# Attention kernel: two matmuls a head in 65 columns with a GpSimd add, four buffers for the probability pair, and another order of work

### What does this kernel compute?

```python
q, k, v = heads(x @ Wq + bq), heads(x @ Wk + bk), heads(x @ Wv + bv)
scores = einsum('bhqd,bhkd->bhqk', q, k) / sqrt(32)
scores = where(adj[:, None] == 0, -inf, scores)
out = einsum('bhqk,bhkd->bhqd', softmax(scores), v)
out = out.transpose(0, 2, 1, 3).reshape(b, s, 512) @ Wo + bo
x = layernorm(x + out)          # (x - mean) / sqrt(var + 1e-5), no scale or shift
```

### What does the change do?

The attention of a unit is computed by eight matmuls: for each head the high probabilities by [V low, V high, 16] in 65 columns, then the low probabilities by [V high, 16] in 33 columns, added to the upper ones. The V-low and V-high products are now beside each other in PSUM; VectorE scales both (256 columns a unit instead of 128) into attn_parts, and GpSimd adds the halves into attn. p_pair has four buffers instead of two. The high part of attn is made after the exponentials of its slot, its low part after the bank's and one slot later, its transpose one slot later, and the next mask in slot 4 instead of 7. At the end the last attention unit comes before the output projection of batch 0 instead of behind it.

```diff
-        p_pair = [sb(f"p_pair{i}", [P, 2 * HW], F16) for i in range(2)]
+        p_pair = [sb(f"p_pair{i}", [P, 2 * HW], F16) for i in range(NT)]
+        attn_parts = [sb(f"attn_parts{i}", [P, HC, 2 * DH], F32) for i in range(2)]
@@ sync
-                    if s in (1, 4) and at_least(g, 1):
-                        turn_attn(g - 1, s // 4)
+                    if s in (2, 5) and at_least(g, 1):
+                        turn_attn(g - 1, s // 5)
@@ gpsimd
+            def attn_sum(g, s):
+                b, c = s // KC, s % KC
+                pool.wait_ge(norm_done, unit(g, s) + 1)
+                if c == 0 and at_least(g, 1):
+                    pool.wait_ge(a_lo_done, batch(g - 1, b) + 1)
+                pool.tensor_tensor(attn[b][:, c * P:(c + 1) * P].rearrange("p (h d) -> p h d", h=HC),
+                                   attn_parts[s % 2][:, :, V_LO:V_LO + DH], attn_parts[s % 2][:, :, V_HI:V_HI + DH],
+                                   ALU.add).then_inc(attn_done, 1)
             def group(g, par, k):
                 for s in range(SLOTS):
+                    before, slot = back(g, s, LAG + 1)
+                    if exists(before):
+                        attn_sum(before, slot)
@@ scalar
-                act.wait_ge(norm_done, unit(g, KC * (b + 1)))
+                act.wait_ge(attn_done, unit(g, KC * (b + 1)))
-                before, slot = back(g, s, 2)
+                before, slot = back(g, s, NT)
-                    if s in (0, 4) and at_least(g, 1):
-                        high_part_attn(g - 1, s // 4)
                     ...
                     exponentials(g, s)
                     high_part_probs(g, s)
+                    if s in (0, 4) and at_least(g, 1):
+                        high_part_attn(g - 1, s // 4)
@@ vector, head_norm
-                dve.tensor_tensor(attn[b][:, c * P:(c + 1) * P].rearrange("p (h d) -> p h d", h=HC),
-                                  av_view[s % 2][:, :, 0:DH],
-                                  inv_sum[s % 2][:].unsqueeze(2).to_broadcast([P, HC, DH]),
+                wait(dve, attn_done, u - 1)
+                dve.tensor_tensor(attn_parts[s % 2][:], av_view[s % 2][:, :, 0:2 * DH],
+                                  inv_sum[s % 2][:].unsqueeze(2).to_broadcast([P, HC, 2 * DH]),
                                   ALU.mult).then_inc(norm_done, 1)
@@ vector, group
-                    if s in (1, 4) and at_least(g, 1):
-                        low_part_attn(g - 1, s // 4)
                     if s > 0 and TASKS[s - 1][0] != Y and has_next(g):
                         low_part_bank(g + 1, *TASKS[s - 1], nxt)
+                    if s in (2, 5) and at_least(g, 1):
+                        low_part_attn(g - 1, s // 5)
                     ...
-                    if s == 7 and has_next(g):
+                    if s == 4 and has_next(g):
                         make_mask(g + 1, nxt, k + par)
@@ tensor, attend
-                    o = av_view[s % 2][:, j, 0:AC]
-                    mm(o, pT[s % NT][:, j], v_parts[par][:, b, h, V_HI:VC], True, False)
-                    mm(o, pT[s % NT][:, HC + j], v_parts[par][:, b, h, V_HI:VC], False, False)
-                    ins = mm(o[:, 0:DH], pT[s % NT][:, j], v_parts[par][:, b, h, V_LO:V_LO + DH], False, True)
+                    mm(av_view[s % 2][:, j, 0:VC], pT[s % NT][:, j], v_parts[par][:, b, h, 0:VC], True, False)
+                    ins = mm(av_view[s % 2][:, j, V_HI:VC], pT[s % NT][:, HC + j], v_parts[par][:, b, h, V_HI:VC],
+                             False, True)
@@ tensor, end
             attend(LAST, SLOTS - 2, LAST % 2)
+            attend(LAST, SLOTS - 1, LAST % 2)
 
             y_bank(LAST, 0)
-            attend(LAST, SLOTS - 1, LAST % 2)
```

More of the change, by code:

```diff
@@ L40, in build_program @@
     VC = 2 * DH + 1
-    AC = DH + 1
-    AS = DH + 2
     VS = 2 * DH + 2
@@ L175, in build_program @@
         b_out_ps = av_ps[1]
-        av_view = [a[:, 0:HC * AS].rearrange("p (h c) -> p h c", h=HC) for a in av_ps]
+        av_view = [a[:, 0:HC * VS].rearrange("p (h c) -> p h c", h=HC) for a in av_ps]
         xT_loaded = sem("xT_loaded")
@@ L217, in build_program @@
         moments_done = sem("moments_done")
+        attn_done = sem("attn_done")
         res_made = sem("res_made")
@@ L257, in turn_probs @@
                 sp.sem_inc(sync_goes, 1)
-                sp.dma_start_transpose(pT[s % NT][:], p_pair[s % 2][:]).then_inc(p_turned[s % NT], 16)
+                sp.dma_start_transpose(pT[s % NT][:], p_pair[s % NT][:]).then_inc(p_turned[s % NT], 16)
             def turn_attn(g, b):
@@ L362, in _ @@
             all_groups(pool, group)
+            attn_sum(LAST, SLOTS - 4)
             normalize(LAST - 1, 1)
+            for s in range(SLOTS - 3, SLOTS):
+                attn_sum(LAST, s)
             normalize(LAST, 0)
@@ L417, in high_part_probs @@
                 act.wait_ge(exp_done, unit(g, s) + 1)
-                before, slot = back(g, s, 2)
+                before, slot = back(g, s, NT)
                 if exists(before):
                     act.wait_ge(p_turned[slot % NT], 16 * turn_round(before, slot))
-                act.activation(p_pair[s % 2][:, 0:HW], probs[s % 2][:], ACT.Copy, scale=P_UP).then_inc(p_hi_done, 1)
+                act.activation(p_pair[s % NT][:, 0:HW], probs[s % 2][:], ACT.Copy, scale=P_UP).then_inc(p_hi_done, 1)
             def group(g, par, k):
@@ L483, in low_part_probs @@
                 dve.wait_ge(p_hi_done, unit(g, s) + 1)
-                dve.scalar_tensor_tensor(out=p_pair[s % 2][:, HW:2 * HW], in0=probs[s % 2][:], scalar=P_UP,
-                                         in1=p_pair[s % 2][:, 0:HW], op0=ALU.mult,
+                dve.scalar_tensor_tensor(out=p_pair[s % NT][:, HW:2 * HW], in0=probs[s % 2][:], scalar=P_UP,
+                                         in1=p_pair[s % NT][:, 0:HW], op0=ALU.mult,
                                          op1=ALU.subtract).then_inc(p_lo_done, 1)
@@ L503, in head_norm @@
                 u = unit(g, s)
-                b, c = s // KC, s % KC
                 dve.wait_ge(av_done, u + 1)
-                dve.reciprocal(inv_sum[s % 2][:], av_view[s % 2][:, :, DH]).then_inc(inv_done, 1)
+                dve.reciprocal(inv_sum[s % 2][:], av_view[s % 2][:, :, V_ONE]).then_inc(inv_done, 1)
                 dve.wait_ge(inv_done, u + 1)
-                if c == 0 and at_least(g, 1):
-                    dve.wait_ge(a_lo_done, batch(g - 1, b) + 1)
-                dve.tensor_tensor(attn[b][:, c * P:(c + 1) * P].rearrange("p (h d) -> p h d", h=HC),
-                                  av_view[s % 2][:, :, 0:DH],
-                                  inv_sum[s % 2][:].unsqueeze(2).to_broadcast([P, HC, DH]),
+                wait(dve, attn_done, u - 1)
+                dve.tensor_tensor(attn_parts[s % 2][:], av_view[s % 2][:, :, 0:2 * DH],
+                                  inv_sum[s % 2][:].unsqueeze(2).to_broadcast([P, HC, 2 * DH]),
                                   ALU.mult).then_inc(norm_done, 1)
```

### What did one profiled run look like?

One profiled execution on the slowest core, in us unless ns is written; L12 is line 12 of the kernel. 1 busy time (PEld: TensorE's weight loads), 2 busy tenths in 40 slices (PEclk: granted clock), 3 DMA queues, 4 the chain that ended last, 5 costly groups with the idle time before them and its releaser, 6 DMA issues.

```text
span 954.5 us, 34911 instructions
## 1 busy us (share of the span) xinstructions
PE 878.0 (92%) x11784; PEld 607.3 (64%) x11784; DVE 813.0 (85%) x3449; ACT 682.0 (71%) x1745; POOL 284.8 (30%) x386
## 2 busy tenths in 40 slices
PE   6989989999999999999999999999999999999853
PEld 4666656666666676666667666676666666666531
DVE  5778878889889988888898888898888989889882
ACT  5776767777777777777777777777777777677750
POOL 0122233333233332323333233333332333323122
PEclk9999999999999999999999999999999999999977
DMA  7387787776677776667777667776766777765772
GB/s 287 68 139 126 134 154 168 151 148 141 137 164 168 167 162 133 140 146 170 170 159 162 136 132 158 170 170 149 153 139 136 163 167 170 158 143 127 133 137 69
DMA packets 362286, 143.31 MB, mean 150 GB/s; under 512 B 340752, under 2 KB 344848, under 8 KB 361872
## 3 DMA queue, kind: packets, MB, share of 16 engines
q1 hardware_dynamic: 362256, 142.93, 70.2%
HBM read 42.21 MB, written 16.78 MB: 62 GB/s over the span
## 4 chain that ended last, share of the span: by engine, by line
DVE 42%; PE 29%; DMA 10%; issue 10%; SPq 5%; DVEq 2%; ACT 2%; POOL 0%; POOLq 0%; ACTq 0%
PE proj_ps L610 23%; DVE masked L497 11%; DVE p_pair L484 10%; DMA pT<-p_pair 9%; DVE stats L526 5%; DVE y L523 5%; PE score_ps L610 3%; PE av_ps L610 2%; DVE a_pair L463 2%; DVE v_parts L470 2%; SPq L258 2%; SPq L267 2%; DVE kT_lo L477 2%; DVE qT_lo L477 1%; ACT p_pair L422 1%
## 5 line engine op out<-in xcount | busy, mean ns | idle before, releaser
L412 ACT ACTIVATE probs<-masked,minus_max 128x128 f32<-128x128 f32 x1024 | 326.6, 391 | 166.0 <-DVE minus_max L497 165.8
L497 DVE CUSTOM_DVE_ANT_0 masked<-score_ps,mask 128x128 f32<-128x128 f32 x1024 | 236.6, 287 | 70.6 <-PE score_ps L610 52.9
L422 ACT ACTIVATE p_pair<-probs 128x512 f16<-128x512 f32 x256 | 161.3, 630 | 68.7 <-DMA pT<-p_pair 58.5
L484 DVE SCALAR_TENSOR_TENSOR p_pair<-probs,p_pair 128x512 f16<-128x512 f32 x256 | 198.5, 775 | 10.7 <-ACT p_pair L422 10.2
L610 PE MATMUL proj_ps<-wo_hi,aT 128*128 128x512 f16 x512 | 169.2, 393 | 19.9 <-DVE kT_lo L477 9.8
L230 POOL TENSOR_TENSOR xT_lo<-xT_raw,xT_hi 128x512 f16<-128x512 f32 x60 | 72.6, 1210 | 326.9 <-ACT xT_hi L375 326.9
L610 PE MATMUL proj_ps<-xT_hi,wk_hi 128*128 128x256 f16 x512 | 140.3, 274 | 21.6 <-DVE qT_lo L477 21.4
L610 PE MATMUL proj_ps<-xT_hi,wq_hi 128*128 128x256 f16 x512 | 141.1, 276 | 13.2 <-DVE wq_lo L578 8.0
L610 PE MATMUL proj_ps<-xT_lo,wq_hi 128*128 128x256 f16 x512 | 140.6, 275 | 0.0
L610 PE MATMUL proj_ps<-xT_hi,wq_lo 128*128 128x256 f16 x512 | 140.4, 274 | 0.0
L610 PE MATMUL proj_ps<-xT_hi,wk_lo 128*128 128x256 f16 x512 | 139.6, 273 | 0.0
(11 more groups left out here) (58 smaller groups left out, 1537.3 us busy)
## 6 DMA issues: line engine op xcount, KB each, us to landing
xT_raw<-x_cols SPq DMA_DIRECT2D x32, 512.0 KB, 4.3
x_in<-x_rows SPq DMA_DIRECT2D x32, 512.0 KB, 5.1
out<-y SPq DMA_DIRECT2D x64, 256.0 KB, 2.7
adj_in<-adj SPq DMA_DIRECT2D x32, 128.0 KB, 2.4
pT<-p_pair SPq DMA_TRANSPOSE x256, 3.1
w_land<-weights SPq DMA_DIRECT2D x2, 1024.0 KB, 7.6
w_land<-weights SPq DMA_DIRECT2D x4, 256.0 KB, 5.6
x_res<-weights SPq DMA_DIRECT2D x1, 1024.0 KB, 9.4
```

The lines of the kernel that those rows point to most:

```text
L412: ins = act.activation(probs[s % 2][:, j * S:(j + 1) * S], masked[s % 2][:, j], ACT.Exp, bias=minus_max[s % 2][:, j:j + 1], scale=-1.0)
L422: act.activation(p_pair[s % 2][:, 0:HW], probs[s % 2][:], ACT.Copy, scale=P_UP).then_inc(p_hi_done, 1)
L484: dve.scalar_tensor_tensor(out=p_pair[s % 2][:, HW:2 * HW], in0=probs[s % 2][:], scalar=P_UP, in1=p_pair[s % 2][:, 0:HW], op0=ALU.mult, op ...
L497: ins = dve.tensor_tensor_reduce(masked[s % 2][:, j], score_ps[j][:, s % HC], mask[par][:, s // KC], -EXP_SCALE, 3.0e38, ALU.add, ALU.min, ...
```

### How long did it take before?

| what | value |
|---|---|
| time, median of three runs | 959.31 us |
| the profiled execution, its time / its span | 957.52 us / 954.5 us |
| TensorE busy (share of the span) | 878.0 us (92%) |
| VectorE busy | 813.0 us (85%) |
| ScalarE busy | 682.0 us (71%) |
| GpSimd busy | 284.8 us (30%) |
| chain that ended last, by engine | VectorE 42%, TensorE 29%, DMA 10%, issue 10%, SyncE's queue 5% |
| high part of p_pair (L422), 256 times | 630 ns each; 68.7 us idle before it, 58.5 us of them until the DMA pT<-p_pair |
| low part of p_pair (L484), 256 times | mean 775 ns, median 687, longest 1676 |
| residual add on GpSimd (L327), 512 columns, 64 times | mean 1385 ns |
| TensorE's granted clock in the profiled execution | 0.982 of full speed |

### What was expected?

The prediction had VectorE and TensorE limit the group in turn, with TensorE's 27.43 us as nearest floor. From 959.3 us it took 11 for the groups and 5 for the end: 943 us, range 928 to 959.

### What happened to the run time?

New time over old: 1.0051, so slower.

The changed kernel takes 962.63 us (median of 14 runs, 959.44 to 967.09) against 958.03 us for the kernel before (14 runs). The ratio is 1.0051, with a 95% interval from 1.0035 to 1.0067: about half a per cent slower, where 943 us and a faster kernel were forecast.

The account below looks back on a forecast made before the run.

Parts of the forecast that it names:

- GpSimd's sum, put at nothing: GpSimd adding attn's halves: some 0.45 us a unit, estimated from its residual add, mostly beside the masking of scores; no loss counted.
- The way to slower that the forecast named: VectorE limits every slot; GpSimd's adds stretch its SBUF operations: 1.04 us plus 0.1 a unit, less 1.03; about 980, chance 0.14.
- The wider scaling, 0.13 us a unit: VectorE's scaling of 128 more columns at 1.02 ns each: 0.13 us a unit, 0.52 in its half, 1.04 a group.
- TensorE's saving, 0.04 us a unit: Attention matmuls on TensorE: columns stay 392 a unit, four weight loads go; saves some 0.04 us a unit, 0.3 a group.
- TensorE's busy time of 27.43 us a group as the nearest floor: Mid-kernel group of 28.20 us: TensorE's own work of 27.43 us was taken as the nearest lower limit.
- 0.35 us a group as what is left of all gains: Gain left per group once VectorE and TensorE limit each other: 0.35 us, times 32 is 11 us.
- The 1.03 us a group that VectorE's half was said to lose: Slots 6 to 1, with the chain on VectorE: mask (0.43 us) and one low part of attn (0.60) move out.
- The four buffers, and the 58.5 us of ScalarE's wait: ScalarE awaits the transpose before overwriting p_pair, 58.5 us in the table; four buffers were to take that wait away.
- The end, 5 us: Kernel end: second output projection starts when the first ends, at 937.9 instead of 943.5 us; less GpSimd's add, 5 us.

### Why was the prediction wrong?

A unit is the attention of four heads of one graph, and a group has eight of them. The forecast was 943 us and faster; measured are 962.6 us against 958.0.

The main cause of the outcome: the change of order and buffers gained 45 us (alone it took the kernel from 959.6 to 914.4 us), and GpSimd's sum gave 50 us back (962.6 us with it, 912.8 us without it). The sum did not do so by its own 0.46 us a unit: no low part of p_pair overlaps it. GpSimd works in program order, and the sum makes it wait in every slot for VectorE's scaling by the row sum; the long two-input operations behind it (the residual add, 1.27 us, and the low part of x, 1.16 us) then start right behind the sum, some 0.6 us after the scaling, and so run into the moment at which VectorE wants to make the low part of the probabilities in p_pair. That instruction waits for GpSimd's to end: three a group last 1.33 to 1.56 us instead of 0.69. With the same work and the long operations released by that instruction instead, the kernel takes 907.9 us. Without the sum two low parts a group are still stretched, by 0.36 us on average; with it three are, by 0.75 us.

The sum closes. The low part of p_pair takes 959 ns in the changed kernel and 770 without the sum, eight times a group: 1.51 us. The group takes 28.54 and 26.98 us: 1.56 us.

Point by point:

- **GpSimd's sum, put at nothing: "it has room, and most of this falls beside the masking of scores."** This is the step that failed; it cost 50 us. It is true of the sum itself: 63% of its time lies beside the masking, which takes 286 ns, 287 before. The step leaves out what stands behind the sum in GpSimd's order. A busy share of 30% says nothing of when an engine's operations run, and in the kernel before that was set by other inputs, so that only three low parts in two groups met one.
- **The way to slower that the forecast named, about 980 us: GpSimd's adds stretch VectorE's work, and VectorE is the limit.** It named the instruction that decided, but put 0.1 us a unit on it and a chance of 0.14 on slower; measured are 0.18 us (959 against 775 ns). It also blamed the adds themselves, and what met the low part of p_pair were the operations behind them. And it held VectorE to be the limit in every slot. By its terms with the measured sizes the group would be 1.06 + 1.47 - 1.03 = 1.50 us longer; it is 0.44 us longer (28.54 against 28.10). That VectorE had waited in part of the group before (it was busy for 24.93 of 28.20 us) fits this; the share of it was not measured.
- **The wider scaling, 0.13 us a unit.** Right: 425 against 292 ns. With the saving on TensorE beside it, it did not show in the time: with scaling and matmuls new and no sum the kernel takes 912.8 us, with neither 914.4.
- **TensorE's saving, 0.04 us a unit.** Too small by half: eight matmuls take 0.21 us in the chain, twelve took 0.29. Nothing of it could be seen in the changed kernel, where TensorE has 9% of the chain.
- **TensorE's busy time of 27.43 us a group as the nearest floor, and 0.35 us a group as what is left of all gains.** Too small by a factor of three for the gains. With the order and buffers changed alone the group takes 27.06 us, 1.04 less than before, and its chain runs on TensorE in the group that was followed: 2.70 + 0.29 + 0.33 = 3.32 us in its shortest slots, 26.6 us if all eight were such, 27.2 us in that group. So the busy time, in which the profile models the end of each matmul, was above what the same matmuls need and no floor. The 1.03 us a group that VectorE's half was said to lose should have been taken at nearly its full size: the order alone took 0.82 us a group off. Of that, 0.22 us is the low part of p_pair, shorter by 27 ns eight times a group, which the forecast did not count; so the nearness of the two figures is luck in part.
- **The four buffers, and the 58.5 us of ScalarE's wait.** The forecast had the buffers take this wait away, and they did (13.3 us of idle time are left); that gained 16 us. The order alone, with two buffers, gained 34 us while ScalarE still waited 58.5 us for the transpose: most of that wait was slack of an engine that was not the limit.
- **The end, 5 us from the last attention unit going ahead of the first output projection.** Right: 21.5 us from the last low part of p_pair to the end, against 26.8, and the second output projection now starts when the first ends.

That GpSimd's instruction and the low part of p_pair exclude each other is what the timelines show: in 80 of 80 cases VectorE's ends 0.54 to 0.56 us behind GpSimd's, whatever the overlap was. By the Trainium skill, page "SBUF — State Buffer", section "Who interferes with whom", a VectorE instruction with two SBUF inputs contends with a GpSimd instruction that reads SBUF, one with at most one SBUF input outside the two-port modes does not, and whoever issues first holds the shared port pair for the whole instruction. The trace agrees on each count. The low part of p_pair has two inputs in SBUF and waits; the masking has one in PSUM and keeps its 286 ns. And where the low part of p_pair came first, in the kernel before, it was the residual add that took 1.72 us instead of 1.27. The timeline of the kernel before, VectorE and then GpSimd:

```profile
494.24 1.48 DVE L484 SCALAR_TENSOR_TENSOR p_pair<-probs,p_pair 128x512 f16<-128x512 f32 x1
```

```profile
495.14 1.72 POOL L327 TENSOR_TENSOR x_res<-x_in,b_out 128x512 f32<-128x512 f32 x1
```

What stays open: why the new attention, sum included, costs 25 us on the order of before (984.2 against 959.6) and 48 us on the new one (962.6 against 914.4), with the same low part of p_pair (949 and 959 ns). That part of VectorE's delay fell, in the old order, into time in which it waited anyway fits this, but was only argued.

### What carries over to other kernels?

A new wait in the program order of an engine with much room is not free because the engine is idle: it sets when everything behind it starts. Before giving GpSimd an operation that waits for VectorE, look up in the timeline which of its long two-input operations will then follow, and which VectorE instruction with both inputs in SBUF comes at that time; if they meet, put the long one first and release it by that VectorE instruction, which here took the kernel from 962.6 to 907.9 us. And price a move out of the half of a loop that limits it at its full size before discounting it by another engine's busy time.

### What did the runs show of the hardware?

VectorE's scalar_tensor_tensor on two fp32/fp16 tensors in SBUF (128 x 512, 687 ns alone) did not run at a slower rate beside a GpSimd tensor_tensor in SBUF: in 80 of 80 cases of the changed kernel it ended 0.54 to 0.56 us after that had ended, wherever the overlap began, as if all but the first 0.14 us of it had to wait. It works the other way round too: GpSimd's var_eps, a single column, took 0.72 us instead of 0.19 where the low part of p_pair had started 0.02 us ahead of it, and its scaling of y, with one tensor in SBUF, 1.12 us instead of 0.78 where the low part of attn had started 0.20 us ahead. From the timeline of the changed kernel, VectorE and then GpSimd:

```profile
436.73 0.69 DVE L500 SCALAR_TENSOR_TENSOR p_pair<-probs,p_pair 128x512 f16<-128x512 f32 x1
...
438.12 0.68 DVE L479 SCALAR_TENSOR_TENSOR a_pair<-attn,a_pair 128x512 f16<-128x512 f32 x1
```

```profile
429.31 0.19 POOL L345 TENSOR_SCALAR var_eps<-moments 128x1 f32<-128x1 f32 x1
...
430.35 0.78 POOL L351 TENSOR_SCALAR y<-y,minus_mean,inv_std 128x512 f32<-128x512 f32 x1 [0.22 <-POOL inv_std L348]
...
436.75 0.72 POOL L345 TENSOR_SCALAR var_eps<-moments 128x1 f32<-128x1 f32 x1
...
438.32 1.12 POOL L351 TENSOR_SCALAR y<-y,minus_mean,inv_std 128x512 f32<-128x512 f32 x1 [0.22 <-POOL inv_std L348]
```
